# Graph attention layer on one core: node units ahead of source units, and the key matching on ScalarE

### What is the reference?

```python
h = jnp.maximum(_layernorm(x), 0.0)
h = (h @ W_node).reshape(n, H, HD)                      # H = 4, HD = 16
attn = (h*attn_src).sum(-1)[src] + (h*attn_dst).sum(-1)[dst] + edge_attr @ W_edge
attn = jnp.where(attn >= 0, attn, 0.2 * attn)
attn_max = jnp.zeros((n, H)).at[dst].max(attn)
attn = jnp.exp(attn - attn_max[dst])
attn_sum = jnp.zeros((n, H)).at[dst].add(attn)
attn = attn / (attn_sum[dst] + 1e-8)
out = jnp.zeros((n, H, HD)).at[dst].add(h[src] * attn[:, :, None])
y = out.reshape(n, 64) + h.reshape(n, 64)
return x + (y - mu) * jax.lax.rsqrt(var + 1e-5) * gamma + beta
```

### What was edited?

All node units come first, then all source units. The half groups start at every third unit, not every fourth, and end at unit 71, not 80; the fetches of node terms sit behind earlier gathers. 42 zero fills of the output start only once source units are being scaled; 14 stay behind the last unit. `match_keys` moves from VectorE (one comparison) to ScalarE (an absolute difference per tile, then one ReLU of 1 minus it); the key rows get a third buffer; the opening of the chunk loop is reordered.

```diff
-    order = []
-    for u in range(NU):
-        order.append(u)
-        if u >= 8 and u % 4 == 0:
-            order.append(NU + u // 4 - 2)
-    order += [v for v in range(NU, UNITS) if v not in order]
+    order = list(range(UNITS))
-    halves = {28 + 4 * n if n < 10 else 59 + n: n for n in range(2 * GROUPS + 2)}
+    halves = {28 + 3 * n if n < 10 else 50 + n: n for n in range(2 * GROUPS + 2)}
-    fetch_at = {5: [0], 8: [1], 12: [2], 16: [3], 20: [4], 23: [5, 6, 7], 25: [8], 27: [9]}
+    fetch_at = {4: [0], 6: [1], 8: [2], 10: [3], 13: [4], 16: [5], 17: [6, 7], 19: [8], 20: [9]}
-    LINK_AT = 81
+    LINK_AT = 76
...
-                if u >= 12 and u % 2 == 0:
-                    clear_out(cleared)
-                    cleared += 1
...
             late = NU - 14
-            for u in range(cleared, late):
-                if u % 2 == 0:
-                    sp.wait_ge(block_done, 36 + (u - cleared) * (BLOCKS - 40) // (late - cleared))
+            for u in range(late):
+                if u % 3 == 0:
+                    sp.wait_ge(scaled, NU + 1 + u * (SU - 3) // late)
                 clear_out(u)
...
-            for c in range(1, NC):
+            take_sums(1)
+            take_tails(2)
+            turn_carry(2)
+            for c in range(2, NC):
...
+            def match_keys(c):
+
+                a, n = chunk_at[c], chunks[c]
+                act.wait_ge(keys_in[c % KEY_SLOTS], 16 * (c // KEY_SLOTS + 1))
+                if c == 0:
+                    act.wait_ge(peaks_turned, 1)
+                    act.wait_ge(tops_ready, 1)
+                if c == 2:
+                    act.wait_ge(lines_turned, 1)
+                if c >= SAME_SLOTS:
+                    act.wait_ge(summed, c - SAME_SLOTS + 1)
+                at = same[:, c % SAME_SLOTS, 0:n, :]
+                for j in range(n):
+                    last = nc.scalar.activation(at[:, j, :], key_rows[:, c % KEY_SLOTS, j, :], ACT.Abs, bias=less_key[:, a + j:a + j + 1])
+                last.then_inc(keys_off, 1)
+                act.wait_ge(keys_off, c + 1)
+                nc.scalar.activation(flat(at), flat(at), ACT.Relu, bias=1.0, scale=-1.0).then_inc(same_ready, 1)
+
+            match_keys(0)
             exponents(0)
             copy_weights(0)
+            match_keys(1)
+            copy_carry(0)
             exponents(1)
-            copy_carry(0)
             copy_weights(1)
             exponents(2)
+            copy_carry(1)
+            match_keys(2)
             copy_weights(2)
             exponents(3)
-            copy_carry(1)
             copy_weights(3)
+            match_keys(3)
             for c in range(2, NC):
                 copy_carry(c)
+                if c + 2 < NC:
+                    match_keys(c + 2)
...
-                V.tensor_tensor(same[:, c % SAME_SLOTS, 0:n, :], key_rows[:, c % 2, 0:n, :],
-                                keys[:, a:a + n].unsqueeze(2).broadcast_to([P, n, P]), ALU.is_equal).then_inc(same_ready, 1)
```

More of the change, by code:

```diff
@@ L55, in gnn_layer_kernel @@
     NONE = float(1 << 20)
-    X_SLOTS, H_SLOTS, LD_SLOTS, NODE_SLOTS, SAME_SLOTS, Y_SLOTS = 3, 3, 5, 3, 3, 4
-    order = []
-    for u in range(NU):
-        order.append(u)
-        if u >= 8 and u % 4 == 0:
-            order.append(NU + u // 4 - 2)
-    order += [v for v in range(NU, UNITS) if v not in order]
+    X_SLOTS, H_SLOTS, LD_SLOTS, NODE_SLOTS, SAME_SLOTS, KEY_SLOTS, Y_SLOTS = 3, 3, 5, 3, 3, 3, 4
+    order = list(range(UNITS))
     place = {v: q for q, v in enumerate(order)}
-    halves = {28 + 4 * n if n < 10 else 59 + n: n for n in range(2 * GROUPS + 2)}
+    halves = {28 + 3 * n if n < 10 else 50 + n: n for n in range(2 * GROUPS + 2)}
     last_unit = [min(NU - 1, -(-P * P * (t + 1) // UN) - 1) for t in range(GROUPS)]
-    fetch_at = {5: [0], 8: [1], 12: [2], 16: [3], 20: [4], 23: [5, 6, 7], 25: [8], 27: [9]}
+    fetch_at = {4: [0], 6: [1], 8: [2], 10: [3], 13: [4], 16: [5], 17: [6, 7], 19: [8], 20: [9]}
     ROWS_AT = 3
     MORE_SLOTS = 4
-    LINK_AT = 81
+    LINK_AT = 76
     ATTR_SLOTS, ATTR_AT = 3, 9
@@ L107, in gnn_layer_kernel @@
         scatter_idx = sb("scatter_idx", [P, NT], i32)
-        keys = sb("keys", [P, NT])
+        less_key = sb("less_key", [P, NT])
         dst_f = sb("dst_f", [P, GR, P + 1])
@@ L205, in gnn_layer_kernel @@
         final = ExitStack()
-        key_rows = sb("key_rows", [P, 2, U, P], scope=final)
+        key_rows = sb("key_rows", [P, KEY_SLOTS, U, P], scope=final)
         sums = ExitStack()
@@ L297, in gnn_layer_kernel @@
         terms_ready = sem("terms_ready")
-        keys_in = [sem(f"keys_in{s}") for s in range(2)]
+        keys_in = [sem(f"keys_in{s}") for s in range(KEY_SLOTS)]
+        tops_ready = sem("tops_ready")
+        keys_off = sem("keys_off")
         same_ready = sem("same_ready")
@@ L451, in clear_out @@
                     .then_inc(zeroed, 16)
-            quarters = cleared = 0
+            quarters = 0
             for u in range(NU + 2):
@@ L497, in load_keys @@
             def load_keys(c):
-                if c >= 2:
-                    sp.wait_ge(same_ready, c - 1)
+                if c == 2:
+                    sp.wait_ge(peaks_ready, 1)
+                if c >= KEY_SLOTS:
+                    sp.wait_ge(keys_off, c - KEY_SLOTS + 1)
                 n = chunks[c] * P
-                sp.dma_start(key_rows[:, c % 2].rearrange("p t q -> p (t q)")[:, 0:n],
+                sp.dma_start(key_rows[:, c % KEY_SLOTS].rearrange("p t q -> p (t q)")[:, 0:n],
                              key_table[chunk_at[c]:chunk_at[c] + chunks[c], :].rearrange("t q -> (t q)").partition_broadcast(P))\
-                    .then_inc(keys_in[c % 2], 16)
+                    .then_inc(keys_in[c % KEY_SLOTS], 16)
             def place_carry(c):
@@ L518, in _ @@
                 clear_out(u)
+            load_keys(2)
             for c in range(NC):
                 place_carry(c)
-                if c + 2 < NC:
-                    load_keys(c + 2)
+                if c + KEY_SLOTS < NC:
+                    load_keys(c + KEY_SLOTS)
             for u in range(NU + 2):
@@ L1046, in scale @@
                 v, n = order[q], unit_n(q)
-                if q >= UNITS - 2:
+                if q >= UNITS - 3:
                     dve.wait_ge(scaled, q)
@@ L1092, in prepare_dst @@
                 dve.wait_ge(prep_turned, 1)
-                V.tensor_copy(keys[:, :], psX[:, 0:NT])
+                V.tensor_scalar(less_key[:, :], psX[:, 0:NT], -1.0, None, ALU.mult)
                 V.tensor_copy(scatter_idx[:, :], psX[:, BANK:BANK + NT]).then_inc(prep_taken, 1)
@@ L1259, in _ @@
             dve.wait_ge(peaks_ready, 1)
-            link(V.tensor_tensor(top, peak[:, :, :, :], peak_r[:, :, :, :], ALU.max))
+            V.tensor_tensor(top, peak[:, :, :, :], peak_r[:, :, :, :], ALU.max).then_inc(tops_ready, 1)
             dve.wait_ge(peaks_turned, 1)
@@ L1268, in arguments @@
             def arguments(g):
+                dve.wait_ge(tops_ready, 1)
                 for ends, same_end in ((0, same_first), (1, same_last)):
@@ L1328, in _ @@
             arguments(0)
-            match_keys(0)
             terms(0)
@@ L1333, in _ @@
             terms(1)
-            match_keys(1)
             arguments(2)
@@ L1339, in _ @@
             terms(2)
-            match_keys(2)
             for c in range(1, NC):
@@ L1343, in _ @@
                     terms(c + 2)
-                    match_keys(c + 2)
                 if c + 1 < NC:
```

### Where does the old version spend its time?

One profiled execution on the slowest core, in us unless ns is written; L12 is line 12 of the kernel. 1 busy time (PEld: TensorE's weight loads), 2 busy tenths in 40 slices (PEclk: granted clock), 3 DMA queues, 4 the chain that ended last, 5 costly groups with the idle time before them and its releaser, 6 DMA issues.

```text
span 1233.4 us, 18010 instructions
## 1 busy us (share of the span) xinstructions
PE 624.3 (51%) x5077; PEld 602.2 (49%) x5077; DVE 1021.3 (83%) x3029; ACT 630.4 (51%) x2336; POOL 851.2 (69%) x820
## 2 busy tenths in 40 slices
PE   2458876667570756565499999999400000000000
PEld 2457776666570756554399999999400000000000
DVE  5899988898892968898878888878589999999757
ACT  5379998778680955363100000000067676776535
POOL 5777777777777777721077887788777677776760
PEclk9879999798885877687555555555555555555555
DMA  4458987898792859955423333323579999999754
GB/s 109 145 160 287 280 303 237 274 306 270 241 331 78 276 170 360 364 180 159 150 103 137 108 107 135 109 107 112 188 247 352 354 352 350 352 351 330 272 201 177
DMA packets 157236, 281.39 MB, mean 228 GB/s; under 512 B 33356, under 2 KB 90085, under 8 KB 157136
## 3 DMA queue, kind: packets, MB, share of 16 engines
q1 hardware_dynamic: 110354, 185.81, 44.6%
q10 hardware_dynamic: 20126, 67.03, 14.8%
q0 software_dynamic: 26656, 27.40, 8.3%
HBM read 188.05 MB, written 94.79 MB: 229 GB/s over the span
## 4 chain that ended last, share of the span: by engine, by line
POOL 59%; issue 20%; DVE 8%; DMA 6%; PE 3%; ACT 3%; ACTq 0%; SPq 0%; POOLq 0%; DVEq 0%
POOL out_dram L592 34%; POOL rows L558 24%; DMA hot<-step_dst 2%; DMA out_dram<-rows,scatter_idx 2%; ACT relu_row L851 2%; DVE stats L1036 1%; PE psH L637 1%; POOL step_row L558 1%; DMA y_agg<-out_dram 1%; DVE hot L1157 1%; DMA more_hot<-step_dst 1%; PE psT L626 1%; DMA a_step<-nodes_a,step_node 1%; PE psC L637 1%; DVE rows L1059 1%
## 5 line engine op out<-in xcount | busy, mean ns | idle before, releaser
L592 POOL DMA_INDIRECT out_dram<-rows,scatter_idx x394 | 448.2, 1137 | 181.4 <-issue 130.0
L558 POOL DMA_INDIRECT rows<-in_x_dram,src_idx x394 | 379.0, 962 | 126.4 <-issue 119.8
L851 ACT ACTIVATE relu_row<-x_in,shift 128x64 f32<-128x64 f32 x784 | 193.6, 341 | 45.6 <-DVE var L1042 45.6
L626 PE MATMUL psT<-ident,relu_row 128*128 128x128 f32 x589 | 94.5, 308 | 102.2 <-ACT relu L844 90.2
L934 ACT COPY carry_row<-psT 14x68 f32<-14x68 f32 (+3 forms) x30 | 6.1, 204 | 252.2 <-PE psT L805 252.2
L626 PEld LDWEIGHTS psT<-ident,relu_row 128*128 128x128 f32 x589 | 75.6, 159 | 114.2 <-issue 102.0
L1036 DVE BATCH_NORM_STATS2 stats<-x_in 128x6 f32<-128x64 f32 x784 | 104.2, 209 | 9.0 <-DMA x_in<-in_x_dram 9.0
L851 ACT ACTIVATE relu_row<-rows,shift 128x64 f32<-128x64 f32 x394 | 97.3, 338 | 14.5 <-DVE var L1042 13.5
L637 PE MATMUL psH<-w_pair,relu 128*128 128x136 f32 (+1 forms) x674 | 100.9, 312 | 0.0
L637 PE MATMUL psC<-w_pair,relu 128*128 128x136 f32 (+1 forms) x672 | 97.3, 305 | 0.0
L637 PEld LDWEIGHTS psH<-w_pair,relu 128*128 128x128 f32 x674 | 97.3, 224 | 0.0
(11 more groups left out here) (197 smaller groups left out, 1328.0 us busy)
## 6 DMA issues: line engine op xcount, KB each, us to landing
hot<-step_dst ACTq DMA_DIRECT2D x58, 512.0 KB, 7.0
x_in<-in_x_dram SPq DMA_DIRECT2D x55, 448.0 KB
nodes_h<-h_row SPq DMA_DIRECT2D x55, 448.0 KB
out_dram<-zeros SPq DMA_DIRECT2D x55, 448.0 KB
y_h<-nodes_h SPq DMA_DIRECT2D x55, 448.0 KB, 6.4
y_agg<-out_dram SPq DMA_DIRECT2D x55, 448.0 KB, 7.3
y_x<-in_x_dram SPq DMA_DIRECT2D x55, 448.0 KB, 5.1
out_dram<-y_out ACTq DMA_DIRECT2D x55, 448.0 KB, 6.8
```

The costliest lines, as they stand in the source:

```text
L558: nc.gpsimd.indirect_dma_start(out=to, out_offset=None, in_=table, in_offset=bass.IndirectOffsetOnAxis(ap=index, axis=0)).then_inc(done, 16)
L592: nc.gpsimd.indirect_dma_start(out=out[:, :], out_offset=bass.IndirectOffsetOnAxis(ap=scatter_idx[:, j:j + 1], axis=0), in_=rows[:, j, 0:F ...
L626: last = nc.tensor.transpose(psT[:, m * P:(m + 1) * P], flat(relu_row[:, q % 2, 2 * m:2 * m + 2, :]), ident[:, :])
L851: last = nc.scalar.activation(relu_row[:, q % 2, j, :], unit_slot(q)[:, j, :], ACT.Relu, bias=shift[:, q % 4, j:j + 1], scale=2.0)
```

### How long did it take before?

| | |
|---|---|
| median of 3 runs | 1237.6 us |
| profiled execution, its time | 1235.23 us |
| its span | 1233.4 us |
| busy VectorE, GpSimd, ScalarE | 1021.3, 851.2, 630.4 us |
| scatters, `L592` | x394, 448.2 us, mean 1137 ns |
| gathers, `L558` with `rows` | x394, 379.0 us, mean 962 ns |
| key matching, `L1283` | x30, 57.3 us, mean 1910 ns |
| in the chain that ended last | GpSimd 59%, of the span: scatters 34%, gathers 24% |

### What did the forecast say?

GpSimd's queue was taken to bound both changed stages. An earlier start of 22 us (25 us less waiting, about 3 us opening delay) plus 25 us from scatters gave 47 us: 1237.6 to about 1190 us, range 1168 to 1218 us.

### Did it help?

Run time went down by 0.87%.

The changed kernel takes 1225.03 us (median of 5 runs, 1224.34 to 1228.94), the one before 1236.63 us on the same chip (5 runs, 1235.58 to 1238.47): a ratio of 0.9913, with a 95% interval of 0.9894 to 0.9931. It is 11.6 us faster, where 47 us were forecast, and the time lies above the stated range of 1168 to 1218 us.

A forecast was written before the change was run, and what follows sets the result against it.

The forecast's parts named there:

- The new order takes no gather away, so they still end at about 531 us.: GpSimd's gathers: the new order removes none, so they end at about 531 us, as before.
- the strongest way to the other side: GpSimd's queue blocks on fetches before node stores; gathers slip 40 us, time 1245 us; slower by over 0.2%: 0.08.
- The wait of 30.3 us for the last half group: GpSimd after the gathers: waiting shrinks from 30.3 to about 5 us, 25 us less; first scatter near 593 us.
- The matching on ScalarE would cost 3 us: Opening of the chunk loop: matching the first chunks on ScalarE may delay it by about 3 us.
- The scatters would lose 25 us of stretching: Chunk loop: moving the comparison frees about 1.1 us per cycle, 30 us over 28 cycles, of which 25 counted.
- the 5 us taken off: Chunk loop: only 25 of 30 us counted, as VectorE's multiplication still stretches one scatter.
- The cycle of the loop: Chunk loop: one cycle takes 9.4 us, set by TensorE, and stays so; ScalarE's longer work should hide within it.
- The last stage, which adds, normalizes and stores, would take 295 us: Last stage on VectorE: 5.3 us per unit, 295 us; starts 22 us earlier, would end before scatters let it.

### Why was the prediction wrong?

The forecast was 1190 us, 47 us below the kernel before; measured were 1225.03 us, 11.6 us below the 1236.63 us of its own comparison. The direction was right, the size was not. The main cause: the gain that the new order of units was to bring turned into a loss, since GpSimd, which runs its queue in order, stood 32.9 us at fetches of node terms placed ahead of their node stores. The gathers ended 31.6 us later and the first scatter came 5.0 us later than before. With these fetches moved behind later gathers, and nothing else, the changed kernel took 1195.86 us, a ratio of 0.9686 to the kernel before, against 0.9913 as it was.

- **"The new order takes no gather away, so they still end at about 531 us." This is the step that failed.** The gathers ended at 563 us. The change put the fetch of node terms for the fourth group behind the gathers of 11 source units, where GpSimd arrives at about 225 us, but the nodes it reads were stored only at 244 us; that one wait was 19.2 us, and four others made the rest. The sum added the order's benefit and left the fetches' waits at zero. The same mechanism stood in the prediction as the strongest way to the other side, with gathers 40 us late and 1245 us; the delay came out at 32 us, and with the changed order, half groups, fetches and zero fill alone and the matching left on VectorE the kernel took 1241.23 us, a ratio of 1.0047 to the kernel before. All slower outcomes together were given 8%; the wait should have been a term of the sum.
- **The wait of 30.3 us for the last half group would go, and 25 us of it reach the first scatter.** The wait went: 0.30 us is left ahead of the fetch that had it. But the late gathers took its place, and the first scatter came at 620.0 us, not 593 us. With the fetches moved it came at 590.7 us, 24.3 us earlier than before. The mechanism was right, if the fetches stand where their data are ready, and what lies between the last unit and the first scatter needed no extra time: 41.6 us from the last unit scaled to the first scatter after, 42.0 us before.
- **The matching on ScalarE would cost 3 us at the opening of the chunk loop, ahead of the first scatter.** It cost nothing ahead of the first scatter and 6 us behind it (269.6 us before from the first scatter to the start of the last stage, 275.6 us after): the term was put in the wrong place and was half its size. The trace shows TensorE waiting 7.37 us there for an exponent that stands behind the third chunk's matching in ScalarE's queue; no run moved that matching.
- **The scatters would lose 25 us of stretching in the chunk loop.** The mechanism was right: with the key matching on ScalarE and the loop's new opening alone, in the old order of units, the scatters' busy time fell by 33.8 us (448.2 to 414.4 us, mean 1137 to 1052 ns), where about 30 us were estimated. From the first scatter to the last it took only 23.7 us less, as GpSimd's wait for the second chunk's rows grew from 3.2 to 12.8 us. That this is close to 25 us is partly luck: the 5 us taken off stood for the multiplication's stretching, not for that wait. The cycle of the loop stayed at 9.3 us with TensorE busy throughout (50.00 of the 50 us from 700 to 750), as said.
- **The last stage, which adds, normalizes and stores, would take 295 us and end before the scatters let it, so the gain would arrive.** Mis-sized. The 295 us came from a count of 57 instructions in one window of 50 us, in which instructions cut by the window's edges count whole. VectorE's own starts show a unit every 5.49 us (timeline below; in the kernel before too, with starts at 1050.18 and 1055.67 us), 307 us for 56 units, and with its waits, its start and its end the stage took 329.2 us. In the kernel before, 37.2 us passed from the last scatter's start to the end, the drain behind the scatters; after, it is 48.7 us, and the chain that ended last has no scatter in it: the scatters no longer set the end. So the scatters ended 20.1 us earlier, but the span fell by 8.6 us only. With the chunk loop's change alone, the last scatter started 25.6 us earlier and the span fell by 17.0 us.

The timeline of VectorE in the last stage of the kernel after, one unit's period:

```profile
1044.95 1.10 DVE L1379 TENSOR_TENSOR psX<-y_h,y_agg 128x896 f32<-128x896 f32 x1
1045.96 1.08 DVE L1384 TENSOR_REDUCE y_var<-y_sq 128x14 f32<-128x896 f32 x1
1046.96 1.09 DVE L1395 TENSOR_TENSOR psT<-psT,gamma_b 128x896 f32<-128x896 f32 x1
1048.08 1.10 DVE L1396 TENSOR_TENSOR psT<-psT,beta_b 128x896 f32<-128x896 f32 x1
1049.22 1.09 DVE L1400 TENSOR_TENSOR y_out<-psT,y_x 128x896 f32<-128x896 f32 x1
1050.22 0.23 DVE L1389 RECIPROCAL y_rstd<-y_std 128x14 f32<-128x14 f32 x1
1050.44 1.10 DVE L1379 TENSOR_TENSOR psT<-y_h,y_agg 128x896 f32<-128x896 f32 x1
```

VectorE has no gap here, and the DMA share of the same stretch is 0.99. Which of the two would set the pace if the other were lightened wasn't tried.

So the 47 us split up as follows, in spans (the length of one profiled execution each; by them the two parts alone add up to 13.2 us, where the whole change brought 8.6 us, while the medians of the runs give 11.5 and 11.6 us). The order was to bring 25 us and, alone, cost 3.8 us (1233.4 to 1237.2 us). The loop was to bring 25 us less 3 us at its opening and, alone, brought 17.0 us (1233.4 to 1216.4 us): 21.1 us in the last stage, less 4.1 us by which that stage started later. With the new loop in place and the fetches put where their data are ready, the new order brings 23.6 us more (1216.4 to 1192.8 us), close to the 25 us forecast, and both together bring 40.6 us. These are units, half groups, fetches and zero fill together; none of the four was moved alone, save the fetches. What was missing is thus nearly all in the fetches' wait, which costs 32.0 us of span, and some 5 us in the loop. The moved fetches without the new loop were not run.

### What carries over to other kernels?

When units are moved forward in one engine's order and the fetches that read their results sit in another engine's in-order queue, work out for every fetch two times, when the queue reaches it and when its data are stored, and put the difference into the sum: here the places of the fetches (`fetch_at`) alone decided 29 us. Relieving one engine helps only until the pace of the next stage sets the end; take that pace from the start-to-start time of the stage's repeating unit, plus what its start and end take, not from a count in a window. And an operation moved to an idle engine still has a place in its queue: look at which short, urgent operation it is put ahead of.

### What did the runs show of the hardware?

A GpSimd scatter that starts during a VectorE operation with two inputs in SBUF ends about 0.85 us after that operation does, behind a short one as behind a long one. In the trace of the kernel before, 26 of the 28 scatters that started during a key comparison were stretched, and so were 47 of the 48 that started during the last stage's addition of `y_h` and `y_agg`; all of these ended 0.85 to 0.86 us after the operation. From the timeline of the kernel before, 700 to 720 us (start, duration):

```profile
705.83 1.08 DVE L1291 TENSOR_TENSOR rows<-rows 128x896 f32<-128x896 f32 x1
706.22 1.54 POOL L592 DMA_INDIRECT out_dram<-rows,scatter_idx  x1 [0.30 <-issue]
```

The multiplication ends at 706.91 us and the scatter at 707.76 us, 0.85 us later. In the same stretch the comparison of the keys (2.03 us, from 707.25 us) ends at 709.28 us, and the scatter that met it (2.06 us, from 708.07 us) at 710.13 us, again 0.85 us later. In that trace VectorE operations with one operand in PSUM, like the division and the subtraction of the mean, stretch no scatter: those that start during such an operation alone take 0.98 or 0.99 us. The Trainium skill, "SBUF — State Buffer", section "SBUF: two separate sides", says that VectorE and GpSimd share one pair of ports as an exclusive lock, also for a VectorE operation with two SBUF inputs where the GpSimd operation reads SBUF, and that whichever comes second fully blocks. The trace agrees for a scatter, whose indices lie in SBUF: 1.08 us are added to the 0.98 us scatter that meets the 2.03 us comparison. The kernel that moves only this comparison (and the loop's opening) off VectorE brings the scatters' mean from 1137 to 1052 ns.

The gathers of the first stage show little of this: their mean is 962 ns, against 944 ns in the median. They go at 1.25 us each (0.94 us and 0.30 us between) beside a VectorE that was busy for 41 to 46 of every 50 us between 100 and 350 us before, much of it with statistics that have one input; all 117 gathers that started during such statistics took 0.94 or 0.95 us. But one input does not always spare them. Of the 35 that started during a comparison of bf16 rows with one number per partition, 33 were stretched, to between 1.01 and 1.32 us, and ended 0.81 or 0.82 us after the operation they met. From the kernel before, 411 to 421 us, four such comparisons in one row and a gather that meets the second:

```profile
416.36 2.81 DVE L1157 TENSOR_SCALAR hot<-hot,count_f 128x2048 bf16<-128x2048 bf16 x4
...
417.63 1.02 POOL L558 DMA_INDIRECT rows<-in_x_dram,src_idx  x1 [0.30 <-issue]
```

In all 48 of the 394 gathers were stretched, by about 7 us together. What fills the gathers' stage in the kernel before, then, is the issuing itself: 394 times 1.25 us are 492 of the 523 us from the first gather to the last.
